# Scaling by degrees placed in the block of the aggregation over sources

### What is the reference?

```python
h = node_embed @ W.T + b                       # node_embed = layernorm(x)
deg = segment_sum(ones_like(src), src) + 1.0
dinv = deg ** (-0.5)
m = h * dinv[:, None]
agg = segment_sum(m[dst], src) + m
return agg * dinv[:, None]                     # x = x + this
```

### What does the change do?

The function `stage_scale` is gone. Its instructions for DVE and ACT stand at the head of those engines' programs in `stage_sum_out`, with semaphores of that stage. DVE counts a new semaphore `parts_ready` up with every block scaled. SyncE waits for 25 blocks (`NSLAB`) before it issues the load of row 0 and for all 49 (`NB`) before that of row 1. In row 0, PE waits before each group's matmuls until the blocks of this group are scaled.

```diff
-def stage_scale(k, h, m_parts):
...
-def stage_sum_out(k, m_parts, rows):
+def stage_sum_out(k, h, m_parts, rows):
...
                     if not isinstance(i, int) or i >= 2:
                         sp.wait_ge(t_done, NQ * (i - 1))
+                    elif i == 0:
+                        sp.wait_ge(parts_ready, NSLAB)
+                    else:
+                        sp.wait_ge(parts_ready, NB)
                     sp.dma_start(rows[par][:, :, :], by_block[:, i, :, :]).then_inc(rows_in[par], 16)
...
+                scaled = Own(dve, sown)
+                scaled(nc.vector.tensor_scalar(k.dinv[:, :], k.deg[:, 0, :], 1.0, None, ALU.add))
+                dve.sem_inc(deg1, 1)
                 nc.vector.tensor_copy(identb[:, :], k.ident[:, :]).then_inc(ident_made, 1)
                 many = dve.value_load(k.many[0:1, 0:1], min_val=0, max_val=1)
+                dve.wait_ge(root_ready, 1)
+                scaled(nc.vector.reciprocal(k.dinv[:, :], k.dinv[:, :]))
+                dve.sem_inc(dinv_ready, 1)
+                for i in range(NB):
+                    dve.wait_ge(hi_ready, i + 1)
+                    nc.vector.scalar_tensor_tensor(m_parts[:, i, 1, :], h[:, i, :], k.dinv[:, i:i + 1],
+                                                   m_parts[:, i, 0, :].bitcast(fp32), ALU.mult, ALU.subtract
+                                                   ).then_inc(parts_ready, 1)
...
+                act.preload_act_table(ACT.Sqrt)
+                act.wait_ge(deg1, 1)
+                nc.scalar.activation(k.dinv[:, :], k.dinv[:, :], ACT.Sqrt).then_inc(root_ready, 1)
+                act.wait_ge(dinv_ready, 1)
+                for i in range(NB):
+                    nc.scalar.mul(m_parts[:, i, 0, :], h[:, i, :], k.dinv[:, i:i + 1]).then_inc(hi_ready, 1)
...
                             copied(i, q)
+                            if isinstance(i, int) and i == 0:
+                                pe.wait_ge(parts_ready, groups[q][-1] + 1)
                             last = add(par, turned[place(q)], q, True, not large)
...
-            stage_scale(k, h, m_parts)
-            stage_sum_out(k, m_parts, rows)
+            stage_sum_out(k, h, m_parts, rows)
```

More of the change, by code:

```diff
@@ L856, in stage_sum_out @@
         new_out = [k.sem(f"c_new_out{i}") for i in range(2)]
+        deg1, root_ready, dinv_ready, hi_ready, parts_ready, sown = map(k.sem, (
+            "c_deg1", "c_root", "c_dinv", "c_hi", "c_parts", "c_sown"))
         t_done, act_out, dve_out, lo_out, mm_done, sum_used, new_ready, own, ident_made = map(k.sem, (
```

### Where does the old version spend its time?

One profiled execution on the slowest core, in us unless ns is written; L12 is line 12 of the kernel. 1 busy time (PEld: TensorE's weight loads), 2 busy tenths in 40 slices (PEclk: granted clock), 3 DMA queues, 4 the chain that ended last, 5 costly groups with the idle time before them and its releaser, 6 DMA issues. The chain is left out here.

```text
span 4767.0 us, 56504 instructions
## 1 busy us (share of the span) xinstructions
PE 3698.9 (78%) x17495; PEld 2592.5 (54%) x17567; DVE 2628.4 (55%) x3264; ACT 1364.4 (29%) x2559; POOL 534.1 (11%) x535
## 2 busy tenths in 40 slices
PE   5921256666665999998898889999789998539991
PEld 3511122222223666665566468888368887438881
DVE  6699779898995344433785457777311111323442
ACT  3300068787875222222232200000200000123441
POOL 2200100000000000000120500000200000241114
PEclk9955679999998999999898999999899999569996
DMA  2000055555555777775201367777567786232215
GB/s 70 0 0 0 19 197 195 191 196 190 197 194 184 230 237 236 229 229 172 67 0 39 117 257 302 299 299 302 169 274 303 312 316 268 70 126 71 80 45 170
DMA packets 451446, 816.68 MB, mean 171 GB/s; under 512 B 17433, under 2 KB 419827, under 8 KB 437248
## 3 DMA queue, kind: packets, MB, share of 16 engines
q1 hardware_dynamic: 431488, 754.36, 44.5%
q0 software_dynamic: 19840, 60.91, 3.6%
HBM read 585.48 MB, written 229.72 MB: 171 GB/s over the span
## 5 line engine op out<-in xcount | busy, mean ns | idle before, releaser
L783 PE MATMUL acc<-wide,hot 128*128 128x512 bf16 x2140 | 569.6, 414 | 283.5 <-ACT acc L762 114.2
L999 PE MATMUL cS<-m_parts,turned 128*128 128x512 f32 x2401 | 707.9, 416 | 1.4 <-DVE turned L939 0.3
L727 DVE TENSOR_TENSOR wide<-ramp,twice 128x8192 bf16<-128x8192 bf16 x138 | 609.5, 4417 | 0.0
L1762 PE MATMUL f1A<-u_parts,f_piece 128*128 128x512 f32 x2401 | 556.0, 392 | 22.2 <-DMA f_piece<-counts 22.2
L1762 PE MATMUL f2A<-u_parts,f_piece 128*128 128x512 f32 x2401 | 551.5, 392 | 23.8 <-DMA f_piece<-counts 23.8
L783 PEld LDWEIGHTS acc<-wide,hot 128*128 128x128 bf16 x2208 | 228.6, 104 | 624.2 <-issue 483.9
L1762 PEld LDWEIGHTS f2A<-u_parts,f_piece 128*128 128x128 f32 x2401 | 453.4, 189 | 122.3 <-DMA f_piece<-counts 26.4
L1762 PEld LDWEIGHTS f1A<-u_parts,f_piece 128*128 128x128 f32 x2401 | 451.7, 189 | 117.3 <-DMA f_piece<-counts 22.9
L999 PEld LDWEIGHTS cS<-m_parts,turned 128*128 128x128 f32 x2401 | 408.9, 190 | 58.5 <-DVE turned L939 8.7
L939 DVE CAST turned<-cT 128x512 fp32r<-128x512 bf16 x294 | 202.3, 688 | 428.0 <-PE cT L986 425.4
L759 ACT ACTIVATE line<-acc 128x1024 f32<-128x1024 f32 (+1 forms) x343 | 318.3, 928 | 160.2 <-PE acc L783 155.6
(11 more groups left out here) (358 smaller groups left out, 4461.6 us busy)
## 6 DMA issues: line engine op xcount, KB each, us to landing
f_piece<-counts SPq DMA_DIRECT2D x50, 3200.0 KB, 10.6
rows<-counts SPq DMA_DIRECT2D x49, 3200.0 KB, 12.4
f_piece<-counts SPq DMA_DIRECT2D x50, 3072.0 KB, 10.4
counts<-line SPq DMA_DIRECT2D x270, 512.0 KB, 2.8
h_raw<-in_L_ffn_w SPq DMA_DIRECT2D x16, 1024.0 KB, 7.3
rest<-p_res POOLq DMA_DIRECT2D x14, 896.0 KB, 4.7
f_old<-rest SPq DMA_DIRECT2D x48, 256.0 KB, 10.6
counts<-line SPq DMA_DIRECT2D x24, 384.0 KB, 2.4
```

The source lines that it names most:

```text
L727: tt(made[:, par, :, :].rearrange("p s (m a) -> p s m a", a=2), ramp[:, lowest:lowest + w].rearrange("p (o m a) -> p o m a", o=1, a=2).to_ ...
L783: last = nc.tensor.matmul(places[:, bass.ds(slot, 1), :].rearrange("p a n -> p (a n)").bitcast(fp32), hot[:, par, s, :], wide[:, par, s, : ...
L999: last = nc.tensor.matmul(pS[par][:, :, :].rearrange("p a d -> p (a d)"), tile[:, n, :], m_parts[:, b, :, :].rearrange("p a d -> p (a d)") ...
L1762: last = nc.tensor.matmul(pA[par][j][:, :, :].rearrange("p a d -> p (a d)"), tile[:, b - lo_b, j * P:(j + 1) * P], u_parts[:, b, :, :].rea ...
```

### What were the times without the change?

| what | value |
|---|---|
| median of 3 runs | 4770.7 us (4759.3 to 4771.24) |
| the profiled execution's own time | 4768.51 us |
| span of the profile | 4767.0 us |
| PE busy, of the span | 3698.9 us (78%) |
| DVE busy | 2628.4 us (55%) |
| ACT busy | 1364.4 us (29%) |
| mean granted TensorE clock, share of full speed | 0.889 |

### What happened to the run time?

Run time stayed within half a per cent, down by 0.16%.

| | before | with the change |
|---|---|---|
| median, 22 runs each | 4765.24 us (4759.3 to 4771.29) | 4758.24 us (4752.0 to 4763.28) |
| ratio of the times | 1 | 0.9984, 95% interval 0.9977 to 0.9991 |
| the profiled execution's own time | 4768.51 us | 4758.45 us |
| span of the profile | 4767.0 us | 4757.0 us |
| PE idle before the first transpose of row 0 | 38.8 us | 27.8 us |

The medians differ by 7.0 us; the interval of the ratio, as a time, is 4 to 11 us less than before.

A forecast was written before the change was run, and what follows sets the result against it. The prediction took the serial scaling, first load and TensorE start as the path, then TensorE's pace of 15.0 us a row. Its sum was 4770.7 - 9.8 = 4760.9 us, given as 4761 us, range 4752 to 4769 us.

The forecast's parts named there:

- Nothing overlaps at the stage's start, and after it TensorE sets the pace: Before row 0, scaling, load and TensorE run in turn, TensorE idling 38.8 us; afterwards one row takes 15.0 us.
- The load goes 9.8 us earlier and takes 12.7 us: Row 0's load goes after 25 scaled blocks, near 1477.3 us, taking 12.7 us; TensorE starts near 1490.1 us, 9.8 us sooner.
- The new waits cost nothing: In row 0, TensorE's waits per group of four cost nothing: all 49 blocks are scaled by 1486.95 us.
- The load of row 1 lands near 1499.6 us, and the first row's work keeps TensorE until about 1503 us, so there is no second wait: At row 1, the second load, issued near 1487.1 us, comes before TensorE finishes row 0.
- The way to the other side: At the stage's start and row 1: 10 us wait returns, 3 us delay, 4774 us; slower by over 0.3%: chance 0.04.
- 9.8 us in all, 4761 us: Whole kernel: only TensorE's first start in the stage moves, everything later shifts by 9.8 us, about 0.2%, giving 4760.9 us.

### Why was the prediction right?

The main cause is shown: the load of the first row of counts, for which TensorE stands idle, goes out 9.8 us earlier (10.09 us after the first scaled block instead of 19.90 us), and TensorE starts that much sooner. With the load held back to the 49th block and all else of the change in place, the kernel took 4765.4 us against 4767.26 us before and 4760.01 us with the change, on one chip; with half of that load sent already after 12 blocks it took 4753.26 us. TensorE's start, counted from the end of the stage ahead, moved by 1.4, 10.5 and 14.9 us in these three, and the medians by 1.9, 7.3 and 14.0 us. So of the change's 10.5 us the removed meeting of the engines is worth 1.4 us at the most, by one trace.

- *Nothing overlaps at the stage's start, and after it TensorE sets the pace.* Right. TensorE waits for a load once, 38.8 us before and 27.8 us after, and a row takes 15.0 us in both.
- *The load goes 9.8 us earlier and takes 12.7 us.* The first is exact: 19.90 - 10.09 = 9.81 us. From issue to TensorE's start it was 12.68 us before and 12.40 us after.
- *The new waits cost nothing.* Right for the traces of the change: the first matmuls follow the first transposes after 1.28 us in both, without a wait, because all blocks were scaled at 1468.60 + 19.64 = 1488.24 us and TensorE started at 1491.09 us. With the load in two halves TensorE's transposes started at 1485.82 us, ahead of the last scaled blocks, but its first matmuls only at 1487.53 us, when the last block was done (1467.90 + 19.63 us). So no trace shows TensorE held by these waits, and no run brought its matmuls ahead of the scaling. The first matmuls came 1.71 us after the first transposes there, 0.25 us of it idle until ACT had copied the group out of PSUM, since ACT was still scaling.
- *The load of row 1 lands near 1499.6 us, and the first row's work keeps TensorE until about 1503 us, so there is no second wait.* Right, with more room than forecast: it landed at 1500.4 us, 12.1 us after its issue, where before, issued 0.4 us behind the first load, it had taken 21.6 us. The first row kept TensorE until 1507.20 us, 16.1 us from its start and not 13 us, with a granted clock of 0.50 (1.2 GHz) for the first 5 us of it. The forecast had this length wrong, on the side that did no harm.
- *The way to the other side* (the load slows the scaling, the register load delays the reciprocal, the wait comes back at row 1) did not happen. DVE scaled for 19.64 us with the load running and without it, and its first block came 2.63 us after it had added one to the degrees in both kernels.
- *9.8 us in all, 4761 us.* Measured 4758.24 us, 7.0 us under the 4765.24 us of before, inside the range of 4752 to 4769 us and under the 0.3% that the forecast called no change. That 4761 us came so close is partly luck, as two errors offset each other: the three runs at hand had a median of 4770.7 us, where 22 have 4765.24 us, so the sum began 5.5 us too high, and it took off 9.8 us where the medians say 7.0 us (4 to 11 us), 2.8 us more. At the place itself the traces say 36.9 - 26.4 = 10.5 us (four traces against two), a little more than forecast: 9.8 us from the issue, 0.5 us from a sooner start of the scaling and 0.2 us from a shorter load.

What the medians lack against the traces, about 3 us, was not found in any stretch and stays open. The stage that makes `counts`, which no edit touched, took 835 to 846 us from trace to trace, and the stretch behind the first transpose 3262 to 3268 us, so single traces can't settle 3 us. Of the changed kernel's two traces that stretch is 1 us longer than the mean of the four before, 0.4 us of it in row 0 (16.1 and 16.2 us against a mean of 15.8 us). The gap fits scatter, as 10.5 us lies inside the medians' interval of 4 to 11 us, and the kernel with the load in two halves, which shares the whole change, lacks only 0.9 us (14.0 us by the medians against 14.9 us). A fixed give-back of one or two us is not excluded.

The Trainium skill, page "DMA: Bandwidth & Descriptors", section "Rules for kernel authors", advises to issue a transfer early, compute, and wait for it late, so that its fixed cost runs under other work. The trace agrees with the advice, for more than the fixed cost: from 1478.69 to 1488.24 us, 9.6 of the load's 12.4 us, the load runs under the scaling.

### What carries over to other kernels?

Where an engine's first work in a stage waits for one long transfer, look at what holds the issue of this transfer: here it was a buffer whose last reader was only half of the loop, and waiting for that half alone moved the whole stage by the other half's time. Such a gain is paid once per stage, so set it against the span before expecting to see it: 10 us in 4765 us is less than the 12 us between the lowest and the highest of 22 runs, whose medians still left 4 to 11 us, while the stretch between two marks in the trace, which differs by under 1 us from trace to trace, shows it in one or two. And cut the trace at marks on both sides of the change: the difference of two spans alone also holds the scatter of stages that nobody touched.

### What did the runs show of the hardware?

The load of a row into SBUF, at 336 GB/s from 1485 to 1490 us, cost the scaling on DVE and ACT nothing: the 49 blocks took 19.64 and 19.66 us with it and 19.64 and 19.67 us without. It wrote the first half of the tile `h` while they read the second half. Windows of the changed kernel, with the scaling before and under the load, and once more across the end of the scaling at 1488.24 us (us, busy of PE, PEld, DVE, ACT and POOL, clock, DMA share, GB/s):

```profile
1468.60:1478.60 10.00, 0.00 (x0) 0.00 (x0) 10.00 (x26) 10.00 (x26) 0.00 (x0) 0.50 0.03 11
1478.70:1488.30 9.60, 0.00 (x0) 0.00 (x0) 9.54 (x24) 9.02 (x23) 0.00 (x0) 0.50 0.93 292
1485.00:1490.00 5.00, 0.00 (x0) 0.00 (x0) 3.24 (x9) 2.72 (x7) 0.00 (x0) 0.50 1.08 336
```

The first row's time depends on when TensorE's full clock is granted. After the idle stretch it starts at a granted clock of 0.50, which is 1.2 GHz, and works on until it gets 2.4 GHz. From the first transposes of row 0 to those of row 1 it took 15.1 to 16.2 us in the four traces of the kernel before, 16.1 and 16.2 us in the two of the change and 16.9 us with the load in two halves, 0.4 us of which are the later first matmuls. In the trace of before with 15.1 us the granted clock is 1.00 from 3 us after the first transpose on, in the one with 16.2 us only from 5.5 us on. Windows of the kernel with the load in two halves:

```profile
1485.00:1490.00 5.00, 3.93 (x21) 2.95 (x22) 3.13 (x8) 2.96 (x8) 0.00 (x0) 0.50 0.23 63
1490.00:1495.00 5.00, 5.00 (x27) 3.52 (x27) 1.38 (x2) 0.77 (x2) 0.00 (x0) 0.78 1.08 358
1495.00:1500.00 5.00, 5.00 (x34) 3.54 (x33) 1.38 (x2) 1.29 (x3) 0.00 (x0) 1.00 0.74 235
```

So about 1 us of an earlier start is given or taken by the clock. The Trainium skill, page "TensorE: Matmul & The Clock Gate", section "What's actually happening", says that the point at which the clock rises differs from run to run of one kernel. By that rule the traces agree: the four traces of the kernel before differ by 1.1 us there.
